# State recurrence on VectorE: one product and one scan of 1250 columns per state in place of two of 625

### Which function is being tuned?

```python
dt = jax.nn.softplus(dbc[:, :DT_RANK] @ dt_proj_w.T + dt_proj_b)
Bm = dbc[:, DT_RANK:DT_RANK + D_STATE]
Cm = dbc[:, DT_RANK + D_STATE:]
A = -jnp.exp(A_log)
dA = jnp.exp(dt[:, :, None] * A)
dBx = (dt * xc)[:, :, None] * Bm[:, None, :]

def step(h, t):
    dA_t, dBx_t, C_t = t
    h = dA_t * h + dBx_t
    return (h, h @ C_t)
_, y = lax.scan(step, jnp.zeros((xc.shape[1], D_STATE), xs.dtype), (dA, dBx, Cm))
```

### What does the change do?

One product and one scan cover both halves, which lie one behind the other in memory. The product reads the row of B twice by a broadcast axis. So that the second half starts from zero, its first decay factor is held at zero: it is set once before the loop in both buffers, and ScalarE no longer writes that column. The counts of the semaphores stay as they were, with both halves signalled at the end of the one instruction.

```diff
+        row_twice = PS[:, 3 * BANK:3 * BANK + N].rearrange("p (o n) -> p o n", o=1).to_broadcast([128, C, N])
...
                     if k >= 2 * C:
                         act.wait_ge(S("scanned"), k - 2 * C + 1)
-                    act.activation(dA[:, n % 2, c], dt[:, c], ACT.Exp, scale=Aneg[:, c, n:n + 1]
+                    act.activation(dA[:, n % 2, c, c:N], dt[:, c, c:N], ACT.Exp, scale=Aneg[:, c, n:n + 1]
                                    ).then_inc(S("dA_ready"), 1)
...
             dve.wait_ge(S("dt_ready"), 1)
+            link(dve.memset(dA[:, :, 1, 0:1], 0.0))
 
             for n in range(NS):
                 dve.wait_ge(S("B_mm"), n + 1)
-                for c in range(C):
-                    if n:
-                        dve.wait_ge(S("scanned"), C * (n - 1) + c + 1)
-                    dve.tensor_tensor(dBxP[:, c], dtx[:, c], row_ps, ALU.mult).then_inc(S("B_used"), 1)
-                for c in range(C):
-                    k = C * n + c
-                    dve.wait_ge(S("B_used"), k + 1)
-                    dve.wait_ge(S("dA_ready"), k + 1)
-                    if n >= 2:
-                        dve.wait_ge(S("hc_ready"), k - 2 * C + 1)
-                    dve.tensor_tensor_scan(hss[n % 2][:, c], dA[:, n % 2, c], dBxP[:, c], 0.0,
-                                           ALU.mult, ALU.add).then_inc(S("scanned"), 1)
+                if n:
+                    dve.wait_ge(S("scanned"), C * n)
+                dve.tensor_tensor(dBxP, dtx, row_twice, ALU.mult).then_inc(S("B_used"), C)
+                dve.wait_ge(S("B_used"), C * (n + 1))
+                dve.wait_ge(S("dA_ready"), C * (n + 1))
+                if n >= 2:
+                    dve.wait_ge(S("hc_ready"), C * (n - 1))
+                dve.tensor_tensor_scan(hss[n % 2].rearrange("p c n -> p (c n)"),
+                                       dA[:, n % 2].rearrange("p c n -> p (c n)"),
+                                       PS[:, 0:C * N], 0.0, ALU.mult, ALU.add).then_inc(S("scanned"), C)
                 if n == 0:
                     attention_rows()
```

### What did one profiled run look like?

The page is one execution under the profiler, slowest core; times in us unless marked ns, Lnnn a source line. Parts: engine busy times, 40 slices in busy tenths (PEclk is TensorE's granted clock), DMA queues, the critical chain, the costliest instruction groups (busy, mean ns, idle before and its releaser), DMA issues.

```text
span 619.8 us, 11005 instructions
## 1 busy us (share of the span) xinstructions
PE 462.3 (75%) x3779; PEld 363.5 (59%) x3780; DVE 433.2 (70%) x865; ACT 237.0 (38%) x358; POOL 168.0 (27%) x128
## 2 busy tenths in 40 slices
PE   1688788995799967776657657949898588679781
PEld 0488675665799957776636544526543344348551
DVE  7575776333555485978458447968899999995866
ACT  5445551410344310000058442227973556743421
POOL 0000000200000038888848840000000178871200
PEclk9988979999599998999968967969979598999986
DMA  6000002003278733333322655000000000000001
GB/s 186 2 2 0 1 1 69 1 1 115 71 229 276 247 100 87 83 84 84 84 86 54 161 101 241 1 1 1 1 1 0 1 1 0 0 1 2 0 1 41
DMA packets 18435, 37.47 MB, mean 60 GB/s; under 512 B 8885, under 2 KB 10929, under 8 KB 17633
## 3 DMA queue, kind: packets, MB, share of 16 engines
q1 hardware_dynamic: 8155, 26.58, 13.3%
q0 software_dynamic: 10240, 10.33, 6.9%
HBM read 24.38 MB, written 12.44 MB: 59 GB/s over the span
## 4 chain that ended last, share of the span: by engine, by line
PE 49%; DVE 25%; issue 12%; ACT 8%; DMA 3%; POOL 1%; DVEq 1%; ACTq 0%; SPq 0%; PEld 0%; POOLq 0%; PEldq 0%
PE PS L878 16%; PE PS L975 9%; PE PS L808 6%; PE PS L919 5%; DVE A L1682 3%; DMA A<-table,idx 2%; PE PS L1016 2%; DVE A L1619 2%; PE PS L818 2%; PE PS L1140 2%; DVE A L1511 2%; ACT A L650 2%; DVE PS L1675 2%; PE PS L799 2%; PE PS L1180 1%
## 5 line engine op out<-in xcount | busy, mean ns | idle before, releaser
L448 POOL DMA_INDIRECT A<-table,idx x80 | 106.4, 1330 | 140.5 <-issue 128.6
L878 PE MATMUL PS<-A 125*125 (+1 forms) x1520 | 111.4, 237 | 33.6 <-issue 21.4
L878 PEld LDWEIGHTS PS<-A 125*125 125x125 f16 x1520 | 107.5, 150 | 37.5 <-issue 37.5
L478 POOL TENSOR_TENSOR A<-A 128x625 f32<-128x625 f32 x31 | 39.7, 1292 | 140.6 <-ACT A L752 123.7
L1511 DVE TENSOR_SCALAR A<-iota,edgef,A 125x626 f16<-125x626 f16 x160 | 63.7, 471 | 19.2 <-PE PS L865 18.7
L808 PE MATMUL PS<-A 128*125 128x256 f16 (+1 forms) x350 | 49.9, 299 | 9.1 <-ACT A L769 3.5
L975 PE MATMUL PS<-A 128*125 128x256 f16 x480 | 54.4, 276 | 2.1 <-DVE A L1466 2.1
L975 PEld LDWEIGHTS PS<-A 128*125 128x125 f16 x480 | 54.2, 138 | 2.2 <-issue 2.2
L808 PEld LDWEIGHTS PS<-A 128*125 128x125 f16 (+1 forms) x350 | 43.8, 148 | 13.3 <-DVE A L1453 3.9
L1016 PE MATMUL PS<-A 125*125 125x256 f16 x200 | 34.5, 341 | 18.9 <-issue 8.4
L1140 PE MATMUL PS<-A,ident 128*128 128x512 f32 (+3 forms) x136 | 45.6, 464 | 2.9 <-ACT A L723 1.6
(11 more groups left out here) (273 smaller groups left out, 780.8 us busy)
## 6 DMA issues: line engine op xcount, KB each, us to landing
table<-A SPq DMA_DIRECT2D x16, 560.0 KB
A<-in_w SPq DMA_DIRECT2D x16, 256.0 KB, 4.0
A<-in_w SPq DMA_DIRECT2D x1, 2560.0 KB, 9.0
A<-in_w SPq DMA_DIRECT2D x1, 1536.0 KB, 8.5
counts<-A SPq DMA_DIRECT2D x1, 1367.2 KB
A<-counts SPq DMA_DIRECT2D x1, 1367.2 KB
A<-table,idx POOLq DMA_INDIRECT x80, 3.9
A<-in_rows SPq DMA_DIRECT2D x1, 1280.0 KB, 11.9
```

The lines of the kernel that those rows point to most:

```text
L448: pool.indirect_dma_start(gath_of(t // GR, t % GR), None, table.rearrange("r n f -> (r n) f"), bass.IndirectOffsetOnAxis(idx[:, t:t + 1], ...
L478: pool.tensor_tensor(hc[:, c], hss[n % 2][:, c], Cs[:, n % 2], ALU.mult).then_inc(S("hc_ready"), 1)
L878: mm(PS[0:T, at_:at_ + T], src_[:, s * T:s * T + T], onehot, start=False, stop=False, skip_group_check=True)
```

### How long did it take before?

| | |
|---|---|
| median of 3 runs | 624.82 us (624.38 to 626.02) |
| the profiled execution | 621.6 us, span of the profile 619.8 us |
| first product of the recurrence starts | 483.9 us |
| last scan starts | 554.3 us |
| TensorE busy | 462.3 us (75%) |
| VectorE busy | 433.2 us (70%) |
| ScalarE busy | 237.0 us (38%) |
| GpSimd busy | 168.0 us (27%) |
| the chain that ended last | TensorE 49%, VectorE 25%, issue 12%, ScalarE 8% |
| VectorE busy from 520 to 554 us | 34.00 of 34.00 us |

### Did it help?

Slower: a run takes 1.3% more time than it did.

The kernel takes 633.68 us (629.0 to 635.58, four runs) against 624.6 us of the kernel before (623.71 to 626.02, four runs). The ratio is 1.0132, with a 95% interval of 1.0071 to 1.0193. The medians lie 9.1 us apart, and the ratio, which is that of the means, stands for 8.2 us: about 8 us slower, where 3 were forecast and 630.0 us was the upper end of the range. The profiled execution took 632.55 us, with a span of 630.7 us; that of the kernel before took 621.6 us, 3.0 us less than its own median, with a span of 619.8 us.

A forecast was written before the change was run, and what follows sets the result against it. VectorE was taken to set the pace where the change acts. Recurrence loss 2.5, less 0.5 hidden in waits, plus 0.1 memset and 0.9 at the end made 3.0 us more: 627.8 us, range 625.6 to 630.0 us.

The forecast's parts named there:

- The direction: Whole kernel: slower with chance 0.72, within 0.3% with 0.21, faster with 0.07.
- That dependence, not the number of instructions, sets the period: VectorE, each state: every instruction needs the result before it, so the overlap of about 0.09 us per neighbour pair goes.
- two starts fewer: VectorE, each state: two starts removed but no columns; the opposite case gives 0.06 us back for each, 623.8 us in all.
- The size per state: VectorE, each state: 1.50 + 2.79 = 4.29 us after the change, 0.16 more than before, 2.5 us in 16 states.
- the handovers: VectorE, between dependent instructions: 0.04 us after the scan of about 2.75 us; a dependent product starts every 1.50 us.
- 0.5 were forecast: VectorE in the recurrence: some 0.5 us of the 2.5 us loss hides in its waits on TensorE.
- the memset: Setting the held zero: adds 0.1 us.
- The end: After the last scan: GpSimd's first-half product starts only then; TensorE's last sums and the layer wait, 0.9 us more.
- The later start in the other states: GpSimd's products: hidden, as the result is needed a period later, with room for two of 1.29 us in 4.29.

### Why was the prediction wrong?

**The direction was right, the size was not.** Slower by 3.0 us was forecast, and about 8 us were measured (633.68 against 624.6 us, ratio 1.0132, again 1.0135). Two costs of nearly equal size make it up, both from the same cause: a merged instruction waits for all that it needs and hands over its result once, at its end. The first cost is on VectorE itself, 3.9 us where 2.1 were forecast; the second is behind the last scan, 4.4 us where 0.9 were forecast.

**That dependence, not the number of instructions, sets the period: right.** The forecast was that two starts fewer would not pay for the overlap lost. With the old four instructions and only the change's waits put on them, a state took 4.47 us against 4.12, and the kernel was 0.64% slower. Against that run the merging itself gives back only 0.03 us per state. The Trainium skill, page "VectorE: DVE Perf Modes", section "The DRAIN you can't avoid", reports that a semaphore after each of eight copies cost nothing. The Trainium skill, same page, section "Rules for kernel authors", advises for chained operations to cut their number and not the semaphores. This case disagrees with both: the waits alone cost 0.35 us per state, and four instructions that overlap (4.12 us) beat two that don't (4.44 us).

**The size per state: too small by half.** The forecast took 1.50 us for a dependent product of 1250 columns and 2.79 for the scan with its handover (the time from its end to the start of the next), 4.29 in all. Measured were 1.47 + 0.08 and 2.76 + 0.13, or 4.44. The durations were right (1.47 and 2.76); the handovers, taken as 0.04 us from a chain of products in SBUF, were mis-sized. The loss is 0.32 us per state, not 0.16 (the forecast's own 4.29 - 4.12 is 0.17). Of the 5.1 us that this makes in 16 states 1.4 were not paid, where 0.5 were forecast. About 0.9 of them are at the two places where VectorE waited for TensorE before the change as well: from the second product to the third it takes 6.86 us (6.87 before), and from the seventh to the eighth 4.45 (4.78 before). The rest is in the first and the last state, whose scans no product of a next state follows at once; they lose 0.11 us each. So the recurrence cost 3.8 us and the memset 0.16, where 2.1 were forecast for both.

**The end: right in the first step, and then stopped.** The forecast saw that GpSimd's last product could start only after the whole last scan and put it at 0.9 us; 0.97 was measured. It took all that comes after as unchanged, and that step failed; it is the one that put the time outside the range. Two things follow from the later start. GpSimd's product of the first half now starts together with VectorE's product of the second half, which also reads two operands from SBUF, and takes 1.91 us instead of 1.29: 0.62 us. TensorE has nothing to do for 2.2 us instead of 0.45, and then runs its next 28 matmuls in part at 1.2 instead of 2.4 GHz, which makes them 2.81 us longer. With the 0.97 us that is 4.40 us. With the last scan alone split in two again, the stretch behind it fell from 12.18 to 7.64 us and the kernel took 628.79 us (ratio 1.0038). With nine matmuls of zeros in TensorE's gap and nothing else, the trace shows both stretches of matmuls at their old lengths, and the 2.81 us are gone; the timed runs (631.19 us, ratio 1.0083) agree with that, but their spread is too wide to show it alone. In a trace of the old kernel with only the last state merged, the whole 4.4 us appeared, though its timed ratio of 1.0026 shows 1.6 us, and that difference is unexplained. So the cause is shown in the traces, and its full size in the timed runs of that kernel is not.

**The later start in the other states is hidden: right.** From the second state on, GpSimd's pair of products began after each merged scan, and VectorE waited for none of them; its waits in the recurrence are 2.9 us on TensorE, against 3.2 before.

**Range.** It ran from 625.6 to 630.0 us. Each of the two mis-sized terms can be put in by itself: 627.8 + 1.8 = 629.6 us with the recurrence is still inside it, 627.8 + 3.5 = 631.3 us with the end is outside it.

### What carries over to other kernels?

Before two instructions are merged, look whether they overlap their neighbours now: independent neighbours on VectorE hide the end and the handover of each other, and a merged one that depends on its neighbour shows both, here 0.32 us per state. A merged instruction also releases its consumers once and late. In a steady loop that may be hidden, but at the last pass nothing hides it, so follow the chain past the first late instruction, to the engines that idle meanwhile and what their clock is afterwards. If merging pays inside a loop, keep the last pass in pieces.

### What did the runs show of the hardware?

- TensorE was granted the full clock while it worked 2.75 of 4.40 us, did nothing for 2.2 us, and then ran eight matmuls in 3.54 us (mean granted clock 0.66) that took 2.41 us after a gap of 0.45 us. The same came in a second trace of the change (3.21 us, 0.72) and with only the last state merged (3.48 us, 0.67). Nine matmuls of zeros in the gap kept the clock at 1.00.
- A VectorE instruction with two SBUF inputs and a GpSimd product with two SBUF inputs slow each other, and at the end of the recurrence it is the later one that is lengthened. Where VectorE's product started 0.05 us earlier, it took 0.81 us and GpSimd's 1.91. In the kernel before, GpSimd's had started 0.93 us earlier; it took 1.29 us and VectorE's 1.02. With the scan reading both operands from SBUF for all 16 states, GpSimd's mean went from 1.31 to 2.26 us and the kernel's time to 658.45 us; with one of them in PSUM there is no such loss. The Trainium skill, page "SBUF — State Buffer", section "SBUF: two separate sides", describes a port pair that the two engines share and that a VectorE instruction with two SBUF inputs locks; this case's runs agree.
- A dependent product followed a scan after 0.13 us and a dependent scan followed a product after 0.08 us, while products linked through SBUF followed each other after 0.03 to 0.04 us. Moving the product out of PSUM left the gaps as they were.
